# Attention entry: constants set by ACT beside k, SP stacks each projection by itself, features without a copy of x

**Profile.** The page is one execution under the profiler, slowest core; times in us unless marked ns, Lnnn a source line. Parts: engine busy times, 40 slices in busy tenths (PEclk is TensorE's granted clock), DMA queues, the critical chain, the costliest instruction groups (busy, mean ns, idle before and its releaser), DMA issues. The chain is left out here.

```text
span 3866.7 us, 60118 instructions
## 1 busy us (share of the span) xinstructions
PE 3650.3 (94%) x16736; PEld 2354.9 (61%) x16736; DVE 2262.3 (59%) x2988; ACT 1689.1 (44%) x3212; POOL 2624.3 (68%) x1467
## 2 busy tenths in 40 slices
PE   3999999999999999997975999999999999999799
PEld 2566666666666666656863555555555555555488
DVE  5444444444444444445756777777777767777354
ACT  1344444444444444444542444444444444444354
POOL 2677777778777777773323777887788778777521
PEclk9999999999999999998996999999999999999899
DMA  6334433343344434421114455445544454554100
GB/s 194 81 80 88 103 78 75 84 109 84 81 85 87 95 75 86 87 47 32 44 62 90 80 86 103 83 84 86 103 83 84 83 105 82 85 83 83 40 17 28
DMA packets 419601, 313.68 MB, mean 81 GB/s; under 512 B 254753, under 2 KB 292513, under 8 KB 418465
## 3 DMA queue, kind: packets, MB, share of 16 engines
q1 hardware_dynamic: 414400, 291.48, 38.2%
q10 hardware_dynamic: 5088, 20.97, 1.5%
HBM read 88.35 MB, written 21.50 MB: 28 GB/s over the span
## 5 line engine op out<-in xcount | busy, mean ns | idle before, releaser
L887 POOL TENSOR_TENSOR a_rs<-a_rs,a_p 128x1024 f32<-128x1024 f32 x384 | 916.0, 2385 | 317.9 <-ACT a_p L797 301.0
L814 DVE TENSOR_REDUCE a_nmax<-a_ps_x 128x1 fp32r<-128x1024 f32 x512 | 627.2, 1225 | 759.4 <-PE a_ps_x L620 755.8
L887 POOL TENSOR_TENSOR b_rs<-b_rs,b_p 128x1024 f32<-128x1024 f32 x384 | 916.8, 2387 | 227.0 <-ACT b_p L797 208.9
L814 DVE TENSOR_REDUCE b_nmax<-b_ps_x 128x1 fp32r<-128x1024 f32 x512 | 626.7, 1224 | 326.5 <-PE b_ps_x L620 322.3
L797 ACT ACTIVATE a_p<-a_ps_s 128x512 f32<-128x512 f32 x1024 | 529.7, 607 | 413.6 <-PE a_ps_s L636 412.8
L797 ACT ACTIVATE b_p<-b_ps_s 128x512 f32<-128x512 f32 x1024 | 530.6, 608 | 340.6 <-PE b_ps_s L636 332.0
L652 PE MATMUL a_ps_o<-a_p,a_v 128*64 128x512 f32 x2048 | 467.7, 598 | 0.0
L652 PE MATMUL b_ps_o<-b_p,b_v 128*64 128x512 f32 x2048 | 467.7, 598 | 0.0
L635 PE MATMUL b_ps_s<-b_q,b_k 128*128 128x512 f32 x1024 | 419.5, 410 | 2.9 <-ACT b_p L797 1.5
L635 PE MATMUL a_ps_s<-a_q,a_k 128*128 128x512 f32 x1024 | 416.2, 406 | 3.0 <-DMA a_q<-a_nmax 3.0
L636 PE MATMUL b_ps_s<-b_q,b_k 128*128 128x512 f32 x1024 | 404.7, 395 | 0.0
(11 more groups left out here) (166 smaller groups left out, 5692.8 us busy)
## 6 DMA issues: line engine op xcount, KB each, us to landing
a_k<-a_nat_h SPq DMA_DIRECT2D x256, 128.0 KB, 2.4
a_q<-a_nat_h SPq DMA_DIRECT2D x256, 128.0 KB, 2.4
b_k<-b_nat_h SPq DMA_DIRECT2D x256, 128.0 KB, 3.9
b_q<-b_nat_h SPq DMA_DIRECT2D x256, 128.0 KB, 3.8
a_k<-a_nat_l SPq DMA_DIRECT2D x128, 128.0 KB, 2.4
a_q<-a_nat_l SPq DMA_DIRECT2D x128, 128.0 KB, 2.4
a_rinv<-rows_a SPq DMA_DIRECT2D x128, 128.0 KB, 3.0
b_k<-b_nat_l SPq DMA_DIRECT2D x128, 128.0 KB, 4.0
```

Source lines behind the costliest of these rows:

```text
L814: dve.reduce_max(nmax[:, g % 2, head, qi:qi + 1], ps_x[:].rearrange("p a b -> p (a b)"), AX_X, negate=True).then_inc(s_red, 1)
L887: pool.tensor_tensor(out, out, p[:, bb, i, :], ALU.add).then_inc(s_sum, 1)
```

**Old kernel.**

- time, median of 3: 3870.42 us (3868.67 to 3873.36)
- the profiled execution, its time and span: 3868.46 us, span 3866.7 us
- busy share of the span: PE 94%, DVE 59%, ACT 44%, POOL 68%
- granted TensorE clock, mean: 0.978
- features_a: 0 to 66.2 us; PE busy 15.75, DVE 42.58 us
- entry of a, up to the first maxima: 66.2 to 93.4 us; PE busy 15.72 us
- a, first maxima to first scores: 93.4 to 117.5 us; PE busy 16.00 us
- a after that, 240 to 1000 us: PE busy 758.46 of 760 us
- entry of b, up to the first maxima: 2031.9 to 2068.0 us; PE busy 11.84 us
- b, first maxima to first scores: 2068.0 to 2094.3 us; PE busy 14.75 us
- b after that, 2094.3 to 2200 us: PE busy 99.76 of 105.7 us
- ACT copy of 128x256 (L767), of 128x512 (L757): 0.39 us, 0.60 us

**Computes.**

```python
x = x + attn_a(layernorm(x), kernel, WO)       # 16 heads of 64, softmax(q k^T * scale) v, then WO
x = x + ffn(layernorm(x), w1, b1, w2, b2)      # gelu(h w1 + b1) w2 + b2
x = x + attn_b(layernorm(x), ...)              # own norm, down and up projections, rope on q and k
x = x + ffn(layernorm(x), w1, b1, w2, b2)
# attention, per batch and head:
scores = jnp.einsum('bhsd,bhtd->bhst', q, k) * scale
attn = softmax(scores); out = jnp.einsum('bhst,bhtd->bhsd', attn, v)
```

**Patch.** features_a takes its statistics from x itself and applies the norm from x into h; the copy of a block of x into h and the wait behind it are gone, and a wait for the transposes of two blocks back (s_t) stands ahead of the norm. In attention, the two fills of k2 (64x4096 with zero, then 1x4096 with one) become ACT activations that read a broadcast of zero and ones, POOL sets ones ahead of q2, and SP waits for two counts of s_init. In the entry (t = -1) alone, SP's windows 1 and 3 stack each projection when its own nat_l is there, where they had stacked both at the end of the window.

```diff
@@ -162,15 +162,14 @@
         def dve_window(dve, t, u):
             if live(t, 2, u, BLOCKS):
                 dve.wait_ge(s_x[u], due(t, 16, 16))
-                dve.tensor_copy(h[:, u, :, :], x[:, bass.ds(t * 2 * BT + u * BT, BT), :]).then_inc(s_h, 1)
-                dve.wait_ge(s_h, due(t, 2 * (BT + 1), (BT + 1) * u + 1))
-                norm.stats(dve, t, u, lambda j: h[:, u, j, :])
+                norm.stats(dve, t, u, lambda j: tile_of(x, t * 2 * BT + u * BT + j))
             if live(t, 2, u - 1, BLOCKS):
                 lo(dve, t, u - 1)
             if live(t, 2, u, BLOCKS):
                 norm.shifts(dve, t, u)
+                dve.wait_ge(s_t, due(t, 2 * EC, EC * (u - 1)))
                 for j in range(BT):
-                    norm.apply(dve, j, h[:, u, j, :], h[:, u, j, :]).then_inc(s_h, 1)
+                    norm.apply(dve, j, h[:, u, j, :], tile_of(x, t * 2 * BT + u * BT + j)).then_inc(s_h, 1)
 
         def lo(dve, t, c):
             for k in range(EC):
@@ -184,7 +183,7 @@
 
         def pe_window(pe, t, u):
             if live(t, 2, u, BLOCKS):
-                pe.wait_ge(s_h, due(t, 2 * (BT + 1), (BT + 1) * (u + 1)))
+                pe.wait_ge(s_h, due(t, 2 * BT, BT * (u + 1)))
                 pe.wait_ge(s_lo, due(t, 2 * EC, EC * (u - 1)))
                 transpose_block(pe, ps[:, u, :, :], h[:, u, :, :], ident, s_t)
 
@@ -565,7 +564,7 @@
         ps_o = psum("ps_o", [P, BLOCK])
 
         feat, s_feat = ahead
-        s_init, s_zero, s_tab = sem("s_init"), sem("s_zero"), sem("s_tab")
+        s_init, s_zero, s_one, s_tab = sem("s_init"), sem("s_zero"), sem("s_one"), sem("s_tab")
         s_wkr, s_wqr, s_wvr, s_wor = sem("s_wkr"), sem("s_wqr"), sem("s_wvr"), sem("s_wor")
         s_wk, s_wq, s_wv = sem("s_wk"), sem("s_wq"), sem("s_wv")
         s_unit, s_nat_h, s_nat_l = sem("s_unit"), sem("s_nat_h"), sem("s_nat_l")
@@ -624,7 +623,7 @@
         def scores(pe, t, u, b):
             par, slot = (u // 2) % 2, u % 4
             if isinstance(t, int) and 4 * t + u == 0 and b == 0:
-                pe.wait_ge(s_init, 3)
+                pe.wait_ge(s_init, 2)
             if b == 0:
                 pe.wait_ge(s_shift, due(t, 512, 128 * (u + 1)))
             for i in range(4):
@@ -940,6 +939,10 @@
                 sp.dma_start(q2[0:1, g % 4, head, qi * P:(qi + 1) * P].unsqueeze(2).bitcast(F32),
                              nmax[:, g % 2, head, qi:qi + 1].bitcast(F32)).then_inc(s_shift, 16)
 
+        def entering(t):
+
+            return isinstance(t, int) and t == -1
+
         def sp_window(sp, t, u):
             n = 2 * u + 6
             if live(t, 4, u - 2, NGROUP):
@@ -948,6 +951,9 @@
                 sp.wait_ge(s_norm, due(t, 4, u - 2))
                 to_row(sp, u - 2, 1)
             if u % 2 == 0 and live(t, 8, n, 4 * NPAIR):
+                sp.wait_ge(s_nat_l, due(t, 8, n + 1))
+                stack(sp, n)
+            if u % 2 == 1 and entering(t):
                 sp.wait_ge(s_nat_l, due(t, 8, n + 1))
                 stack(sp, n)
             if live(t, 4, u - 2, NGROUP):
@@ -980,7 +986,10 @@
             if live(t, 4, u - 1, NGROUP):
                 sp.wait_ge(s_rb, due(t, 4, u))
                 sums_to_tile(sp, 0)
-            if u % 2 == 1 and live(t, 8, n, 4 * NPAIR):
+            if u % 2 == 1 and entering(t):
+                sp.wait_ge(s_nat_l, due(t, 8, n + 2))
+                stack(sp, n + 1)
+            elif u % 2 == 1 and live(t, 8, n, 4 * NPAIR):
                 sp.wait_ge(s_nat_l, due(t, 8, n + 2))
             if live(t, 4, u - 1, NGROUP):
                 sums_to_tile(sp, 1)
@@ -989,7 +998,7 @@
                 stack(sp, n + 1)
             if u % 2 == 1 and live(t, 4, u, NGROUP):
                 sp.wait_ge(s_s, due(t, 64, 16 * (u + 1)))
-            if u % 2 == 1 and live(t, 8, n, 4 * NPAIR):
+            if u % 2 == 1 and live(t, 8, n, 4 * NPAIR) and not entering(t):
                 stack(sp, n)
                 stack(sp, n + 1)
 
@@ -1016,22 +1025,19 @@
             if rope is not None:
                 sp.dma_start(cos_t[:], rope[0]).then_inc(s_tab, 16)
                 sp.dma_start(sin_t[:], rope[1]).then_inc(s_tab, 16)
-            sp.wait_ge(s_init, 3)
+            sp.wait_ge(s_init, 2)
             run(sp, sp_window)
 
         @block.gpsimd
         def _(pool):
+            pool.memset(ones[:], 1.0).then_inc(s_one, 1)
             pool.memset(q2[0:D, :, :, :].bitcast(F32), 0.0).then_inc(s_init, 1)
             split(pool, 0, wk_r, wk_h, wk_l, s_wkr, s_unit, 0, s_wk, 0, 2)
-            pool.memset(ones[:], 1.0).then_inc(s_init, 1)
             split(pool, -1, wv_r, wv_h, wv_l, s_wvr, s_vp, due(-1, 4, 4), s_wv, 1, 1)
             run(pool, pool_window)
 
         @block.vector
         def _(dve):
-            dve.memset(k2[0:D, :, :, :].bitcast(F32), 0.0).then_inc(s_zero, 1)
-            dve.wait_ge(s_zero, 1)
-            dve.memset(k2[0:1, :, :, :].bitcast(F32), 1.0).then_inc(s_init, 1)
             if rope is not None:
                 dve.wait_ge(s_tab, 32)
             run(dve, dve_window)
@@ -1039,6 +1045,11 @@
         @block.scalar
         def _(act):
             per_batch = PAIRS // 2
+            flat = k2[:].rearrange("p a b c -> p (a b c)")
+            act.activation(flat[0:D, :], zero[0:D, :].to_broadcast([D, 4 * S]), ACT.Copy).then_inc(s_zero, 1)
+            act.wait_ge(s_zero, 1)
+            act.wait_ge(s_one, 1)
+            act.activation(flat[0:1, :], ones[0:1, 0:1].to_broadcast([1, 4 * S]), ACT.Copy).then_inc(s_init, 1)
             for u in range(4):
                 act_window(act, -1, u)
             for u in range(4):
```

**Estimate beforehand.** TensorE was taken to bound the attentions, so the change would act on the three starts, where it idles. With b's first body, 2 + 2.7 + 4.8 + 0.5 = 10 us, to 3860.5 us, range 3855.5 to 3866.

**Outcome.** The edit hardly moved the run time (-0.2%).

The changed kernel took 3862.49 us (median of 14 runs, 3857.82 to 3864.88), the kernel before 3870.43 us (14 runs, 3866.14 to 3873.36): 7.9 us less, ratio 0.998 (95% interval 0.9971 to 0.9988). The profiled execution took 3859.81 us with a span of 3858.0 us, 8.7 us under the span of before; TensorE was busy for 3652.3 us where it had been 3650.3, DVE for 2242.8 where it had been 2262.3, ACT for 1702.0 where it had been 1689.1.

What follows compares the result with a forecast made beforehand.

Steps and rivals of the forecast that it cites:

- The features: Features block: loses a 0.69 us copy in each of eight blocks; gain 2 us, since stores soon set the pace.
- The entry of a: Start of attention a: first stack goes near 76.7 us instead of 79.39, despite ACT's fills; gain 2.7 us.
- The entry of b: Start of attention b: DVE's second fill leaves the chain, about 2.5 us, and the earlier first stack gives 2.3; gain 4.8 us.
- b's first body: Attention b's first body, TensorE idle 6 of 106 us: second pair's first k half stacked before the shifts, perhaps 0.5 us.
- What a start gains should reach the end, since TensorE-bound work follows it.: Attentions' steady part: TensorE busy 758.46 of 760 us in a, so nothing moves there and starts' gains reach the end.
- the terms of the starts: The three starts, where TensorE idles: features 2 us, entry of a 2.7 us, entry of b 4.8 us.

**Why the prediction held in sum and failed in one step.**

The change took 7.9 us off 3870.4; 10 were forecast, to 3860.5 us, and the measured 3862.5 lay within the range. **The main cause is the stacks of the entry**: with that part alone the kernel took 3863.6 us, 6.7 less than before. The features alone gave 3.8 us, with an interval that reaches to no gain, and the fills by ACT alone nothing (ratio 1.0002).

- *The features, 2 us forecast.* Right: the block ended 2.6 us earlier in the profile, 2.1 us with this part alone. The eight copies of 0.69 us are 5.5 us, but ACT went on waiting 3.7 to 4.0 us for stores in the late blocks, and 10.1 us once, behind the first load of features.
- *The entry of a, 2.7 us forecast, from issuing the first stack when the first k half is there.* The mechanism was right, and up to the first maxima it gave 3.5 us: the first stack was issued 3.8 us sooner. The fills did not hold anything back: I had let them end at about 75 us by the old clock, with the first conversion 1 us late; ACT started with the block at once, the two took 7.23 us (my 3.5 to 3.8 us each was right), and the conversion came 0.1 us later within the block. Behind the first maxima part of it was lost again. There TensorE ran mostly at 1.2 GHz (a granted clock of 1 is 2.4 GHz). The clock first fell when TensorE had just stood idle, for 4.5 us in the kernel before and 3.9 us in the changed one. Behind the first maxima it was 0.65 to 0.71 in the five traces with the old stacks, and these took 22.6 to 24.3 us to the first scores, while the three with the new ones had 0.57 to 0.59 and took 24.7 to 25.6. Over the whole entry the five took 50.6 us in the mean and the three 49.1: 1.5 us rather than 2.7, though the two profiles alone say 3.1. That the lower clock took the difference back fits these figures; no run separates it. The section "Part 1: The HAM clock gate" of the Trainium skill's page "TensorE: Matmul & The Clock Gate" says that TensorE's default is the throttled state and that activity lifts it; the traces agree, with 0.57 to 0.71 in this stretch and 1.00 in the dense one behind it.
- *The entry of b, 4.8 us forecast.* Too small: it gave 6.6 us, 36.1 down to 29.5. The first conversion came 2.0 us sooner in the block (2.5 forecast from the end of DVE's fill, but then DVE waited for the rope table, until 2036.4 us), the third gained 3.0 us more (2.3 forecast), and the last 1.6 us had no term: the last DMA of the first q stack landed 3.5 us after its issue instead of 5.1, and TensorE began 1.6 us sooner behind that issue; SP's stacks there no longer follow one another without a gap, which would explain it and was not tested. Alone the fills took 2.7 us off this stretch and the stacks 4.5.
- *b's first body, 0.5 us forecast from stacking the second pair's first k half sooner.* Not found: the lead was 8.9 us at b's first scores, and between 8.9 and 9.2 until the next feat load.
- *"What a start gains should reach the end, since TensorE-bound work follows it."* **This is the step that failed.** 5.7 us were gained at a's first scores and 2.4 left at b's start. 99.8% busy in the mean says that TensorE has work, and hides three places in a where it stalls. At each batch's 2 MB load of features ACT's load was issued 0.3 us earlier against SP's DMA issues, and the pair of SP issues under way took 1.9 to 2.0 us instead of 1.24. So two of SP's stack DMAs instead of one came behind the load, where they landed in 8.6 to 9.3 us instead of about 3, the DMAs after them came later, and TensorE lost 0.7 to 1.0 us more than before at each. With these loads left out of both kernels that stretch took 1909.6 us in the changed one against 1910.3, although the pairs stayed long: it is the loads that make the shift cost something. In the medians the difference rose from 7.9 to 10.2 us, which is within the noise. The early load was in all nine places of the three kernels with two more instructions on ACT at the entry, and in none of the nine of the three without. Where these two wrote only one column each of a spare tile, it stayed, with up to 2.5 us for a pair, and the whole kernel took 10.4 us more than the kernel before.

That the sum came out is in part luck, as two errors went against each other: the terms of the starts came to 9.5 us, 10 with b's first body, and measured 12.2 in the two profiles; of that 3.3 us were given back between a's first scores and b's start and 0.3 behind b's first scores, which leaves 8.7 there and 7.9 in the medians. One trace does not fix such a remainder: with the features alone and the stacks alone 2.1 and 2.9 us were lost behind b's first scores, where nothing differs from the kernel before. And the three parts alone add up to 10.0 us in the medians; a kernel with the features and the stacks but not the fills was not run.

Why two short instructions far ahead move the load is open, but the trace narrows it. The 0.3 us lie between two of ACT's own register instructions for the load, which start 0.4 us apart in the kernels without the two extra instructions and 0.1 us apart in those with them, and a DMA packet of 8 KB marked as instruction moves with them, from 0.7 to 1.1 us behind the load to 0.9 to 1.0 us ahead of it, onto SP's long issue. The section "Instruction fetch mechanics" of the Trainium skill's page "Runtime: NRT & Kernel Launch" says that each engine's instructions are fetched in blocks, and that a branch out of the fetched blocks stalls; these packets fit that, but the traces do not say which engine's instructions they carry, and no run here shows that a block's edge is the reason. The order in which POOL sets ones and q2 was changed together with ACT's instructions and was not separated. Open too is why the kernel with the empty instructions lost more than the one with the fills, 14.2 against 5.8 us over the stretch from a's first scores to b's start, with as many instructions on ACT.

**What to carry to other kernels.**

An entry that SP serialises is worth looking at: issue each stack when its own data is there, not when the pair is complete. Before counting a gain at the start as one at the end, look for periodic large DMAs in the steady part; there a change of nothing but the entry can move an issue by 0.3 us and cost more than it gave. Test the parts one by one: of three parts here one carried the gain and one gave nothing on balance.

**What the runs showed of the hardware.**

- Six 2 MB loads of features, those of attention a landing in 9 to 14 us, cost 23 us of a TensorE-bound kernel: in the two traces of the kernel before, with and without them, 1.2 to 1.3 us at each of a's and 4.9 to 6.6 us at each of b's. In attention a the stack DMAs of 128 KB that were issued with such a load or within 1.6 us behind it landed in 8.5 to 13.0 us, and those of rinv behind them in 8.0 to 11.8; without the loads the medians are 2.4 and 3.0. Most stacks issued ahead of it, even 0.6 us ahead, landed in 2.2 to 3.6, and five of those issued 1 us ahead in 9.5 to 9.7. The section "Issuing engines are not separate DMA queues" of the Trainium skill's page "DMA: Bandwidth & Descriptors" says that DMAs started by different engines run on the same 16 DMA engines and interleave; the traces agree in these landing times.
- A DMA issue of SP that takes 0.5 to 0.6 us can take 0.9 to 2.5 us, and at the feat loads another engine's issue is not what does it: SP's pair took 1.7 to 2.5 us with ACT's 2 MB load issued 1.0 us into it, as long with no load there at all (2.0 to 2.2 us), and 1.24 us in attention b, where the load came 0.2 to 0.4 us into it. 86 of the 88 stack issues over 0.9 us overlap a DMA packet of instructions of 8 or 16 KB; that the packet delays the issue is likely from that and not shown apart.
- A fill of 64x4096 words of 4 bytes took 3.62 us on ACT from a broadcast column, 3.47 on DVE and 3.50 on POOL, and a fill of one partition by 4096 took ACT 3.61 and DVE 3.47: it is the elements of a partition that count.
- With the old stacks a's entry took 49.5 to 51.6 us up to the first scores in five traces, with a granted clock between 0.65 and 0.71 behind the first maxima: an entry cannot be judged to a microsecond by one trace.
